# Eight of 64 state-space drives on GpSimd, one row of B widened earlier, query copies placed earlier in ScalarE's order

**Profile.** The page is one execution under the profiler, slowest core; times in us unless marked ns, Lnnn a source line. Parts: engine busy times, 40 slices in busy tenths (PEclk is TensorE's granted clock), DMA queues, the critical chain, the costliest instruction groups (busy, mean ns, idle before and its releaser), DMA issues. The chain is left out here.

```text
span 361.6 us, 5633 instructions
## 1 busy us (share of the span) xinstructions
PE 312.2 (86%) x1750; PEld 236.5 (65%) x1750; DVE 298.3 (82%) x743; ACT 214.9 (59%) x504; POOL 188.1 (52%) x225
## 2 busy tenths in 40 slices
PE   8858396798998998699777989897899989999993
PEld 5646395696665747444446855575698658989873
DVE  0899999997988898999999999999949334844945
ACT  4666323233255867579488548797556566765742
POOL 2499997664514053878768797968404600100111
PEclk9989689999999999899989999999999999999998
DMA  8920000000000004454443435344100000000011
GB/s 227 418 100 2 1 0 3 0 1 2 0 2 1 0 4 147 122 158 153 140 137 128 162 106 171 129 132 133 58 2 0 2 0 1 3 0 2 1 31 29
DMA packets 11668, 24.44 MB, mean 68 GB/s; under 512 B 1247, under 2 KB 2399, under 8 KB 11383
## 3 DMA queue, kind: packets, MB, share of 16 engines
q1 hardware_dynamic: 11639, 24.09, 20.0%
HBM read 23.50 MB, written 0.59 MB: 67 GB/s over the span
## 5 line engine op out<-in xcount | busy, mean ns | idle before, releaser
L1070 POOL TENSOR_TENSOR arena<-arena 128x512 f32<-128x512 f32 x63 | 81.0, 1289 | 34.0 <-DVE arena L741 30.4
L741 DVE TENSOR_TENSOR_SCAN arena<-arena,ps 128x512 f32<-128x512 f32 x64 | 77.3, 1209 | 0.1
L1341 ACT ACTIVATE arena<-arena,neg_a 128x508 f32<-128x508 f32 x64 | 43.4, 714 | 6.9 <-DVE arena L741 6.8
L734 DVE TENSOR_TENSOR ps<-arena,ps 128x512 f32<-128x512 f32 x64 | 43.3, 678 | 1.9 <-PE ps L1787 1.9
L769 DVE TENSOR_REDUCE arena<-ps 128x2 f32<-128x496 f32 x32 | 21.4, 667 | 24.8 <-PE ps L1849 24.8
L1803 PE MATMUL ps<-first_in,arena 128*128 128x128 f32 x256 | 40.0, 280 | 1.2 <-POOL arena L1070 1.1
L1115 POOL TENSOR_TENSOR rstd<-veps,mhalf 128x4 f32<-128x4 f32 (+2 forms) x6 | 5.0, 838 | 67.5 <-DVE veps L843 35.5
L1803 PEld LDWEIGHTS ps<-first_in,arena 128*128 128x128 f32 x256 | 32.7, 145 | 10.5 <-issue 3.3
L1787 PE MATMUL ps<-arena,pick_wide 96*128 96x512 bf16 x64 | 25.1, 397 | 15.6 <-DVE arena L741 14.8
L1618 PE MATMUL ps<-arena,first_in 128*128 128x128 f32 (+1 forms) x192 | 25.7, 295 | 10.6 <-POOL arena L966 10.6
L1618 PEld LDWEIGHTS ps<-arena,first_in 128*128 128x128 f32 x192 | 24.7, 209 | 13.0 <-POOL arena L966 12.8
(11 more groups left out here) (287 smaller groups left out, 768.5 us busy)
## 6 DMA issues: line engine op xcount, KB each, us to landing
arena<-c_rows_dram SPq DMA_DIRECT2D x64, 256.0 KB, 3.2
fold_in<-in_fold_dram SPq DMA_DIRECT2D x1, 2056.0 KB, 11.0
late_in<-in_late_dram SPq DMA_DIRECT2D x1, 1423.5 KB, 16.9
early_in<-in_early_dram SPq DMA_DIRECT2D x1, 921.5 KB, 12.8
xres<-in_x_dram SPq DMA_DIRECT2D x1, 512.0 KB, 13.6
kv_ctx<-in_context_dram SPq DMA_DIRECT2D x1, 480.0 KB, 6.8
rows_in<-in_rows_dram SPq DMA_DIRECT2D x1, 384.0 KB, 14.1
first_in<-in_first_dram SPq DMA_DIRECT2D x1, 320.0 KB, 5.1
```

The costliest lines, as they stand in the source:

```text
L734: tt(chain(q), dtu[:, n, cols(g)], chain(q), ALU.mult).then_inc(S("drive"), 1)
L741: nc.vector.tensor_tensor_scan(hist[:, q % NBUF], fade[:, q % NFADE], chain(q), 0.0, ALU.mult, ALU.add).then_inc(S("scan"), 1)
L1070: tt(seen[:, q % NBUF], hist[:, q % NBUF], c_wide[:, q % NBUF], ALU.mult).then_inc(S("read_out"), 1)
L1341: act(fade[:, q % NFADE].rearrange("p (b t) -> p b t", t=T)[:, :, 1:], dt[:, n, cols(g)].rearrange("p (b t) -> p b t", t=T)[:, :, 1:], ACT ...
```

**Old kernel.**

- time, median of 3 runs: 362.29 us (361.38 to 362.82)
- time of the profiled execution: 363.72 us
- its span in the trace: 361.6 us
- PE busy: 312.2 us (86%)
- VectorE busy: 298.3 us (82%)
- ScalarE busy: 214.9 us (59%)
- GpSimd busy: 188.1 us (52%)
- scans, first to last start: 138.3 to 258.7 us

**Reference program.**

```python
# state-space block: u, dt, Bm, Cm are projections of x; A = -exp(A_log)
def step(h, inp):
    u_t, dt_t, B_t, C_t = inp
    dA = jnp.exp(dt_t[..., None] * A)
    h = h * dA + (dt_t * u_t)[..., None] * B_t[:, None, :]
    y_t = jnp.einsum('bds,bs->bd', h, C_t) + D_param * u_t
    return (h, y_t)
...
# cross-attention: queries from the normalized latents
q = ln @ Wq + bq
k, v = jnp.split(kv_input @ Wkv + bkv, 2, axis=-1)
...
attn = jax.nn.softmax(sim, axis=-1)
out = jnp.einsum('bhij,bhjd->bhid', attn, v)
```

**Modification.** Eight steps, `BY_POOL`, get their drive from GpSimd: the queue stores the rows of B beside those of C in DRAM, broadcasts the row of B of such a step into SBUF (two buffers), and GpSimd multiplies it by dt*u after the read-out of three steps before. PE widens no row for them; their PSUM bank holds the decay instead, whose first columns VectorE sets to zero two steps before the scan, and ScalarE writes the rest. The row of B of the third step is widened ahead of `project3(1, 7)` instead of in the loop behind it. In the attention, `query_out` stands before `mixed_out` in ScalarE's order.

```diff
+        b_wide = A(2 * HW).rearrange("p (n t) -> p n t", n=2)
+        pool_drive = A(2 * HW).rearrange("p (n t) -> p n t", n=2)
...
+        BY_POOL = (7, 15, 19, 23, 31, 40, 51, 60)
+        bc_rows = nc.dram_tensor("bc_rows_dram", (2 * NS, BT), F32).ap()
...
-                sp.dma_start(c_rows[:, cols(g)], bc_f[NS:2 * NS, cols(g)]).then_inc(S(f"c_stored{g}"), 16)
+                sp.dma_start(bc_rows[:, cols(g)], bc_f[0:2 * NS, cols(g)]).then_inc(S(f"c_stored{g}"), 16)
                 for q in range(g * NK4, (g + 1) * NK4):
                     sp.wait_ge(S(f"c_stored{g}"), 16)
+                    if q + 2 in BY_POOL:
+                        j = BY_POOL.index(q + 2)
+                        if j >= 2:
+                            sp.wait_ge(S("pool_drive"), j - 1)
+                        sp.dma_start(b_wide[:, j % 2], bc_rows[(q + 2) % NS, cols(g)].partition_broadcast(P)).then_inc(S(f"b_wide{j % 2}"), 16)
...
             def drive_of(q):
                 g, n, s = at_step(q)
-                ve.wait_ge(S("b_mm"), q + 1)
+                if q in BY_POOL:
+                    return
+                ve.wait_ge(S("b_mm"), q + 1 - by_pool(q))
...
             def scan_of(q):
                 ve.wait_ge(S("fade"), q + 1)
-                ve.wait_ge(S("drive"), q + 1)
                 if q >= NBUF:
                     ve.wait_ge(S("read_out"), q - NBUF + 1)
+                if q in BY_POOL:
+                    j = BY_POOL.index(q)
+                    ve.wait_ge(S("pool_drive"), j + 1)
+                    nc.vector.tensor_tensor_scan(hist[:, q % NBUF], chain(q), pool_drive[:, j % 2], 0.0,
+                                                 ALU.mult, ALU.add).then_inc(S("scan"), 1)
+                    return
+                ve.wait_ge(S("drive"), q + 1 - by_pool(q))
...
+            def fade_starts(q):
+
+                ve.wait_ge(S("scan"), q - 2)
+                nc.vector.memset(chain(q).rearrange("p (b t) -> p b t", t=T)[:, :, 0:1], 0.0).then_inc(S("fade_start"), 1)
...
                 if q + 1 < NQ:
                     drive_of(q + 1)
+                if q + 2 in BY_POOL:
+                    fade_starts(q + 2)
                 scan_of(q)
...
+            def drive_of(q):
+
+                g, n, s = at_step(q)
+                j = BY_POOL.index(q)
+                po.wait_ge(S(f"b_wide{j % 2}"), 16 * (j // 2 + 1))
+                if j >= 2:
+                    po.wait_ge(S("scan"), BY_POOL[j - 2] + 1)
+                tt(pool_drive[:, j % 2], dtu[:, n, cols(g)], b_wide[:, j % 2], ALU.mult).then_inc(S("pool_drive"), 1)
...
                 tt(seen[:, q % NBUF], hist[:, q % NBUF], c_wide[:, q % NBUF], ALU.mult).then_inc(S("read_out"), 1)
+                if q + 3 in BY_POOL:
+                    drive_of(q + 3)
...
-                if q >= NFADE:
+                if q in BY_POOL:
+                    ac.wait_ge(S("fade_start"), BY_POOL.index(q) + 1)
+                elif q >= NFADE:
                     ac.wait_ge(S("scan"), q - NFADE + 1)
-                act(fade[:, q % NFADE].rearrange("p (b t) -> p b t", t=T)[:, :, 1:],
+                decay = chain(q) if q in BY_POOL else fade[:, q % NFADE]
+                act(decay.rearrange("p (b t) -> p b t", t=T)[:, :, 1:],
...
+                if 12 <= k < 12 + XH // 2:
+                    query_out(1, 2 * (k - 12))
+                    query_out(1, 2 * (k - 12) + 1)
                 mixed_out(k - 2)
                 if k == NU + 1:
                     columns6_out(1)
-                if 12 <= k < 12 + XH // 2:
-                    query_out(1, 2 * (k - 12))
-                    query_out(1, 2 * (k - 12) + 1)
...
             widen_b(0)
             widen_b(1)
+            widen_b(2)
             project3(1, 7)
             pe.wait_ge(S("diag_d"), NH)
             for q in range(NQ):
-                if q + 2 < NQ:
+                if 0 < q < NQ - 2:
                     widen_b(q + 2)
```

More of the change, by code:

```diff
@@ L285, in decoder, with by_pool @@
         EARLY = 6
-        c_rows = nc.dram_tensor("c_rows_dram", (NS, BT), F32).ap()
+        BY_POOL = (7, 15, 19, 23, 31, 40, 51, 60)
+        bc_rows = nc.dram_tensor("bc_rows_dram", (2 * NS, BT), F32).ap()
+        def by_pool(q):
+            return sum(p <= q for p in BY_POOL)
         def cols(g):
@@ L385, in _ @@
                 sp.wait_ge(S("xdbl"), g + 1)
-                sp.dma_start(c_rows[:, cols(g)], bc_f[NS:2 * NS, cols(g)]).then_inc(S(f"c_stored{g}"), 16)
+                sp.dma_start(bc_rows[:, cols(g)], bc_f[0:2 * NS, cols(g)]).then_inc(S(f"c_stored{g}"), 16)
                 for q in range(g * NK4, (g + 1) * NK4):
                     sp.wait_ge(S(f"c_stored{g}"), 16)
+                    if q + 2 in BY_POOL:
[3 more added lines that the diff above has]
+                        sp.dma_start(b_wide[:, j % 2], bc_rows[(q + 2) % NS, cols(g)].partition_broadcast(P)).then_inc(S(f"b_wide{j % 2}"), 16)
                     if q >= NBUF:
                         sp.wait_ge(S("read_out"), q - NBUF + 1)
-                    sp.dma_start(c_wide[:, q % NBUF], c_rows[q % NS, cols(g)].partition_broadcast(P)).then_inc(S(f"c_wide{q % NBUF}"), 16)
+                    sp.dma_start(c_wide[:, q % NBUF], bc_rows[NS + q % NS, cols(g)].partition_broadcast(P)).then_inc(S(f"c_wide{q % NBUF}"), 16)
             for b, end in PARTS:
```

**Effect.** New time over old: 0.9958, so close to no change.

The changed kernel takes 361.54 us (median of 20 runs, 360.08 to 366.23) against 362.74 us before (20 runs, 361.38 to 363.80). The ratio is 0.9958 with a 95% interval of 0.9945 to 0.9972: faster by 0.4%, where 1.8% were forecast. Some kernels of this study have a second, slower group of executions (3 of these 20 lie at 366.1 to 366.2 us): medians take all in, ratios leave that group out, and where the two differ the ratio is the better measure.

A forecast was written before the change was run, and what follows sets the result against it. VectorE was taken to set the pace in the scan stage, PE and ScalarE handing work to each other behind it. Gains 3.6 + 1.3 + 2.7 less 1.0 make 6.6 us: 355.7 us, range 352.8 to 360.5.

The forecast's parts named there:

- The third row of B, widened ahead of a long block on PE: Before the third drive: widening this row earlier removes VectorE's 1.32 us wait, counted as a gain of 1.3 us.
- ScalarE copies the queries before the attention results: Behind the scans: query copies fill an idle stretch of ScalarE, 0.9 us for each of three rounds, 2.7 us gained.
- Each moved drive gives VectorE 0.58 us: Scan stage: eight moved drives give 4.6 us, less memsets of at most 0.15 us each, 1.2 us: 3.6 us net.
- The eight drives, 10.3 us, fit into GpSimd's idle time: Scan stage: GpSimd pays 1.29 us a drive, and 34.0 us of idle time before its products holds all eight.
- four buffers of history absorb the delay of the next product: Scan stage: the history buffers take up the delay a moved drive puts on GpSimd's next product; no cost charged.
- ScalarE, held at each memset, loses its lead: Scan stage: a moved step's decay waits for its memset, delaying work queued behind it on ScalarE; charged 1.0 us.
- the way to slower times: Scan stage: late ScalarE deliveries cost VectorE 1.2 us at each of eight memsets, 9.6 us, giving 364.3 us; slower had 0.05.

The follow-up runs named there:

- the small parts alone: The change without moved drives, all 64 on VectorE, keeping the earlier third row of B and earlier query copies, against the kernel before: 357.72 us, ratio 0.987.

**Why the prediction was right about two parts and wrong about the third.**

The forecast was 355.7 us, and the kernel took 361.54 us (362.74 before), outside the range of 352.8 to 360.5. The main cause: GpSimd had idle time for the eight drives, but not at the right moments. Eight more products on it, with nothing else moved, made the kernel 3.2 us slower (ratio to the kernel before 0.9957 in place of 0.987), while the forecast put them at nothing. The terms of the sum, one by one:

- *The third row of B, widened ahead of a long block on PE, ends VectorE's wait before the third drive: 1.3 us.* Right. The wait of 1.32 us in front of the third drive is gone, and the second and every later scan up to the first moved step stands 1.43 us earlier relative to the first one.
- *ScalarE copies the queries before the attention results: 2.7 us.* Right in mechanism, slightly small. The rounds of the attention shortened from 5.24 to 4.31 us, and the stretch behind the last scan from 102.9 to 99.9 us. With these two parts alone and every drive on VectorE the kernel took 357.72 us (ratio 0.987, 0.9841 to 0.9899), 4.8 us less than before.
- *Each moved drive gives VectorE 0.58 us, less a memset of up to 0.15 us: 3.6 us for eight.* The local price was right, and the memset cheaper: two scans without a drive between them start 1.13 instead of 1.72 us apart, and the memset of 0.06 us is hidden.
- *The eight drives, 10.3 us, fit into GpSimd's idle time, and four buffers of history absorb the delay of the next product.* This step failed. It put the cost of GpSimd's extra work at nothing, and it was 3.2 us. With all drives left on VectorE and eight products on GpSimd that nobody reads, the ratio to the kernel before was 0.9957 (361.68 us), and 0.987 (357.72 us) without them: 3.2 us by the ratios, 4.0 by the medians. With the loads of these eight products alone it was 357.57 us, so it isn't the transfers. The sum of GpSimd's idle time did hold 10.3 us, but the four buffers do not set the deadline of a read-out. PE adds the read-out of two steps back, and behind that add, in its own order, stand other products and the next widened row, which VectorE needs. A moved drive delays the next read-outs, by more where an input product of dt*u lies beside it (GpSimd worked from 190.01 to 198.76 us without a pause). Between 136 and 262 us PE's weight loads waited 11.0 us for read-outs (2.5 before), and VectorE's drives 5.1 us for widened rows (1.9 before). A second path was overlooked: products of VectorE with both operands in SBUF took longer where one of GpSimd's products was under way. Two of them, 0.68 us each without the unread products, took 1.11 and 1.39 us with them, 1.1 of the 3.8 us by which the scan stage was longer in that trace.
- *The clock was not in the sum.* In the changed kernel's trace the granted clock was 0.66 between 194 and 199 us and 0.58 between 215 and 219, where with the small parts alone, and with the unread products too, it was 1.00 in both. VectorE stood 1.51 and 1.95 us for a widened row at these places. The block of PE's products ahead of the first of these rows took 3.41 us, and takes 1.78 us at the upper level, which is 1.63 us less, so without the lower clock the wait of 1.51 us would not have been. That PE's waits bring the lower clock is what the order of the rows suggests; no run held the clock up.
- *ScalarE, held at each memset, loses its lead: 1.0 us, and as the way to slower times 9.6 us.* As a cost by itself it is not there: ScalarE held at the same eight steps, with all drives on VectorE, left the time at 357.65 us. In the changed kernel VectorE stood for ScalarE 0.99, 0.30 and 0.23 us in the first half of the scan stage, and with the drives moved but without memsets not at all, so a part of the 1.0 us is real there.

What stays open is the rest. Eight gains of 0.58 us, 4.6 us, should have outweighed a cost of 3.2 us, yet moving the drives cost 3.2 us in all (by the ratios): the losses in the whole change are larger than with the unread products, by 3.2 + 4.6 - 3.2 = 4.6 us. In the trace of the change VectorE's waits for PE are 6.3 us (2.0 with the unread products), and those for ScalarE 1.7 (none there). Much of the difference in the waits for PE stands at the two stretches with the lower clock. It may be that a VectorE that needs its rows sooner makes the same delays count for more. How the 4.6 us split into GpSimd's backlog, the clock and ScalarE isn't shown. Letting PE add one step later gave executions of 358.8 to 359.2 and of 363.1 to 365.0 us, which doesn't decide it.

**What to carry to other kernels.**

Before moving work to an engine with idle time, don't stop at the sum of its gaps: follow its next result to its reader. Look what stands behind that reader's instruction in its engine's own order, and when the engine that sets the pace needs it. Compare the added delay with that, not with the number of buffers. When a change bundles small reorderings with a large move, price them apart; here the reorderings gave 4.8 us, and the move took 3.2 us back. An order change that only fills a wait of one engine with ready work (a copy ahead of a copy that isn't ready) was worth what the rows said: 0.93 us a round, where 0.9 was estimated.

**What the runs showed of the hardware.**

A scan of 128x512 f32 on VectorE took 1.21 us with one input in PSUM, also while GpSimd worked. With both inputs in SBUF eight of them took 1.21 to 2.18 us. The longest began at 163.53 us, 0.19 us after the start of a run of four GpSimd products that took 5.90 us in all, where four took 5.06 us in the changed kernel. The Trainium skill, SBUF — State Buffer, section "SBUF: two separate sides", says that VectorE and GpSimd share a port pair, that a VectorE operation with two SBUF inputs takes it against a GpSimd operation that reads SBUF, and that whoever starts first holds it for the whole instruction. The trace agrees: a scan of 1.21 us was 0.97 us longer, and the four products beside it 0.84 us. It also fits that the change itself, whose moved scans take their decay from PSUM, shows 1.22 us for them, and that its product of 32x512 on VectorE with both operands in SBUF took 1.10 us beside GpSimd's moved drive, and 1.39 us in the kernel with the unread products, where it takes 0.68 us with the small parts alone.

Two levels of the granted clock show in the same block of PE's products: 3.41 us at the lower level, 1.78 us at the upper.
